# A fused transformer layer on 8 cores: the feed-forward epilogue is moved between engines, and two preparation steps are moved in the program order

### Which function is being tuned?

```python
x = x + layernorm(attn(layernorm(x), W_qkv, W_out))
x = x + layernorm(ffn(layernorm(x), router_w, w1, b1, w2, b2))

# ffn, on rows xt of 1024 values, F = 4096
router_probs = softmax(xt @ router_w)                # 8 experts
p = top_k(router_probs, 2); p = p / sum(p)
combine = one_hot-weighted p                         # sums to p0 + p1 per row
out = (gelu(xt @ w1 + b1) @ w2 + b2) * sum(combine)
```

### Which lines change?

Three things change in the feed-forward. The bias add and the residual add of the epilogue move from VectorE to GpSimd (with a semaphore of their own, `gS`), and the multiplication by `sc4` moves from VectorE to ScalarE. `c_stats(gc + 1)` now stands before tile 0, and `c_pass1(gc + 1)` behind tile 3. The router's matmuls with their copies (until now behind block 6) and its softmax chain (until now behind block 14) become one function, called behind block 6.

```diff
-    ev_rtcp = {}
-
-    def c_pass2_mm(gc):
+    def c_pass2(gc):
         for t in range(4):
+            qt = gc * 4 + t
             bank = rt_banks[t % 2]
...
             mm_group(bank, mms, waits=list(ev_x2f_evac[(gc, t)]) + [ev_rw])
             r8 = rt8[:, t * 8:(t + 1) * 8]
             wrt = list(rt_slice_prev.get(t, ()))
-            ev_rtcp[(gc, t)] = read_bank(
-                "scalar", [bank],
-                lambda e, d=r8, b=bank: e.copy(d, b.ap[:, 0:8]),
-                waits=wrt, inc="sS")
-
-    def c_pass2_chain(gc):
-        for t in range(4):
-            qt = gc * 4 + t
-            r8 = rt8[:, t * 8:(t + 1) * 8]
-            ev_rt = ev_rtcp[(gc, t)]
+            ev_rt = read_bank("scalar", [bank],
+                              lambda e, d=r8, b=bank: e.copy(d, b.ap[:, 0:8]),
+                              waits=wrt, inc="sS")
             mxr = rsm[:, 0:1]
...
             if fc == 6:
-                c_pass2_mm(gc)
-            elif fc == 14:
-                c_pass2_chain(gc)
+                c_pass2(gc)
         cx2f_free[0] = E.ev("tS")
+        if gc + 1 < 4:
+            c_stats(gc + 1)
         for k in range(4):
...
-            ev_t1 = E.op("vector", lambda e: e.scalar_tensor_tensor(
-                eot[:, :], eot[:, :], 1.0, b2bc[:, :], ALU.mult, ALU.add),
-                waits=[ev_cp, ev_b2], inc="vS")
-            ev_t2 = E.op("vector", lambda e, k=k: e.tensor_scalar(
-                eot[:, :], eot[:, :], sc4[:, k:k + 1], None, ALU.mult),
-                waits=[ev_t1, ev_sc[qt]], inc="vS")
+            ev_t1 = E.op("gpsimd", lambda e: e.tensor_tensor(
+                eot[:, :], eot[:, :], b2bc[:, :], ALU.add),
+                waits=[ev_cp, ev_b2], inc="gS")
+            ev_t2 = E.op("scalar", lambda e, k=k: e.activation(
+                eot[:, :], eot[:, :], AF.Identity, scale=sc4[:, k:k + 1]),
+                waits=[ev_t1, ev_sc[qt]], inc="sS")
...
-            ev_ya = E.op("vector", lambda e, k=k: e.tensor_tensor(
+            ev_ya = E.op("gpsimd", lambda e, k=k: e.tensor_tensor(
                 yt[:, :], eot[:, :], x2rt[:, (k % 2) * H:(k % 2 + 1) * H],
-                ALU.add), waits=wadd, inc="vS")
+                ALU.add), waits=wadd, inc="gS")
...
-            if k == 0 and gc + 1 < 4:
-                c_stats(gc + 1)
-            if k == 2 and gc + 1 < 4:
-                c_pass1(gc + 1)
+        if gc + 1 < 4:
+            c_pass1(gc + 1)
```

More of the change, by code:

```diff
@@ L28 @@
 NDMA = 8
-SEM_NAMES = (["tS", "vS", "sS"]
+SEM_NAMES = (["tS", "vS", "sS", "gS"]
              + [f"dSy{i}" for i in range(NDMA)]
```

### Where does the old version spend its time?

One profiled execution on the slowest core, in us unless ns is written; L12 is line 12 of the kernel. 1 busy time (PEld: TensorE's weight loads), 2 busy tenths in 40 slices (PEclk: granted clock), 3 DMA queues, 4 the chain that ended last, 5 costly groups with the idle time before them and its releaser, 6 DMA issues.

```text
span 1864.4 us, 19379 instructions; the slowest of 8 cores (1842.2 to 1864.4 us)
## 1 busy us (share of the span) xinstructions
PE 1428.8 (77%) x6686; PEld 645.5 (35%) x6816; DVE 593.5 (32%) x1102; ACT 557.0 (30%) x1181; POOL 57.9 (3%) x101
## 2 busy tenths in 40 slices
PE   0488777788788878888888888737968786796697
PEld 0233333333333333333333333313433333342343
DVE  0443443553333333333333333322041132123103
ACT  0402210220122333333333333243353343343433
POOL 1000000000000000000000001010000000000000
PEclk9989899899999898888888888779989898998898
DMA  9322201110400101111101112959011003001002
GB/s 142 57 28 45 46 12 34 23 23 1 85 7 1 29 29 29 29 29 29 29 28 29 29 29 55 176 117 178 2 68 46 1 34 80 1 23 45 23 1 79
DMA packets 51617, 81.55 MB, mean 44 GB/s; under 512 B 19648, under 2 KB 27840, under 8 KB 51520
## 3 DMA queue, kind: packets, MB, share of 16 engines
q0 software_dynamic: 27280, 50.35, 15.4%
q1 hardware_dynamic: 24240, 29.94, 5.1%
HBM read 97.08 MB, written 20.97 MB: 63 GB/s over the span
## 4 chain that ended last, share of the span: by engine, by line
PE 60%; DVE 16%; ACT 8%; issue 8%; DMA 6%; DVEq 1%; ACTq 0%; POOL 0%; SPq 0%; POOLq 0%
PE pAll L185 29%; PE pAll L160 29%; DVE ptb L750 3%; DMA xgb<-xo 3%; DMA qs<-qstage 2%; DVE vt L496 2%; DVE xfg L439 1%; PE pAll L216 1%; DVE m L677 1%; DVE sm L374 1%; DMA qtile<-qs 1%; DVE sm L254 1%; ACT pbuf L688 1%; DVE eot L1205 1%; ACT diagb L730 1%
## 5 line engine op out<-in xcount | busy, mean ns | idle before, releaser
L160 PE MATMUL pAll<-x2f,w1b 128*128 128x512 bf16 x1002 | 232.8, 392 | 56.0 <-ACT h1g L1170 50.1
L160 PE MATMUL pAll<-kf,qtile 128*128 128x512 bf16 x1000 | 250.7, 406 | 18.1 <-ACT pbuf L688 7.9
L185 PE MATMUL pAll<-vt,ptb 128*128 128x512 bf16 x1000 | 223.7, 382 | 2.4 <-DVE ptb L750 0.9
L185 PE MATMUL pAll<-w2b,h1g 128*128 128x512 bf16 x1004 | 220.8, 379 | 5.5 <-ACT h1g L1170 4.6
L677 DVE TENSOR_REDUCE m<-pAll 128x1 f32<-128x512 f32 x128 | 88.5, 692 | 330.8 <-PE pAll L160 329.2
L160 PEld LDWEIGHTS pAll<-x2f,w1b 128*128 128x128 bf16 x1024 | 101.8, 100 | 185.6 <-issue 75.0
L688 ACT ACTIVATE pbuf<-pAll,nb 128x512 bf16<-128x512 f32 x128 | 87.4, 684 | 239.6 <-DVE nb L682 239.6
L160 PEld LDWEIGHTS pAll<-kf,qtile 128*128 128x128 bf16 x1024 | 104.9, 104 | 155.9 <-issue 57.7
L185 PEld LDWEIGHTS pAll<-vt,ptb 128*128 128x128 bf16 x1024 | 100.9, 99 | 123.6 <-issue 4.7
L185 PEld LDWEIGHTS pAll<-w2b,h1g 128*128 128x128 bf16 x1024 | 99.9, 98 | 125.5 <-issue 6.0
L185 PE MATMUL pAll<-wvb,xfg 128*128 128x512 bf16 x504 | 115.2, 379 | 35.9 <-DVE vt L496 35.5
(11 more groups left out here) (108 smaller groups left out, 1022.8 us busy)
## 6 DMA issues: line engine op xcount, KB each, us to landing
xrt<-xo POOLq DMA_DIRECT2D x16, 512.0 KB, 5.2
x2s<-x2t SPq DMA_DIRECT2D x16, 512.0 KB, 3.1
w1b<-w POOLq DMA_DIRECT2D x8, 1024.0 KB, 27.2
w2b<-w POOLq DMA_DIRECT2D x4, 2048.0 KB, 42.1
x2rt<-x2s SPq DMA_DIRECT2D x16, 512.0 KB, 4.1
y<-yt SPq DMA_DIRECT2D x16, 512.0 KB, 2.9
xgb<-xo POOLq DMA_DIRECT2D x16, 256.0 KB, 8.5
qs<-qstage POOLq DMA_DIRECT2D x16, 256.0 KB, 3.3
```

The lines of the kernel that those rows point to most:

```text
L160: return e.matmul(o(), l(), r(), start=st, stop=sp)
L185: return e.matmul(o(), l(), r(), start=st, stop=sp)
```

### How fast was the old version?

| | before |
|---|---|
| measured time, median of 2 (lowest to highest) | 1872.32 us (1870.01 to 1874.64) |
| the profiled execution, its own time / its span | 1865.9 us / 1864.4 us |
| TensorE matmul busy | 1428.8 us (77%) |
| VectorE / ScalarE / GpSimd busy | 593.5 / 557.0 / 57.9 us |
| start of the w2 matmuls of groups 0, 1, 2, 3 | 1335.20, 1488.29, 1642.26, 1795.48 us |
| one pass over `eot` on VectorE: bias / scale / sum / residual add | 1226 / 753 / 1220 / 1225 ns |
| one pass on ScalarE: copy from PSUM / square / normalise | 1009 / 1058 / 1241 ns |

### Faster or slower?

New time over old: 0.9768, so faster.

The changed kernel takes 1826.03 us (median of 11 runs, the lowest 1818.81) against 1868.88 us (median of 10, the lowest 1862.09). The ratio is 0.9768, with a 95% interval from 0.9745 to 0.9791: faster by 2.3%. It was forecast at 1826 us. In some executions of every kernel the cores of one die or of both show a lower granted clock and take longer; they are in the medians and ranges given here, but not in the ratios.

A forecast was written before the change was run, and what follows sets the result against it. TensorE was taken to set the feed-forward's pace, with a few stalls per group. Saving 46 us at changes of group and 4 us at the router, less 3 us at the end, gave 47 us less: 1826 us, range 1811 to 1848.

The forecast's parts named there:

- 46 us from the three changes of group: Feed-forward, between groups: TensorE's 28.6 us per change falls to 13 us, saving about 15.5 us, three times.
- 4 us from the router: Router chain, a TensorE stall of 9.3 us per group: it only moves, giving 1 us less per group.
- 3 us given back at the end: End of the kernel: two slower adds and a slower scale make it 3 us longer.
- a wait of about 7 us for the copies: Change of group: transposes wait behind tile 3's copy, GpSimd add, ScalarE scale and VectorE row sum, about 7 us with hand-overs.
- 6 us to the next w1 matmul: Change of group, after the wait: 5 us of transposes and 1 us for the last copy.
- right behind tile 3's row sum: VectorE's queue at the change of group: of tile 3's epilogue only the row sum, 1.2 us, is left before the transposes.
- 2.5 us for a GpSimd add: Epilogue: a GpSimd add takes twice VectorE's 1.23 us, with bounds of once and three times that.
- the assumed 1.24: Epilogue: the scale moved to ScalarE takes 1.24 us.
- The strongest case against: Epilogue: at 5.5 us per GpSimd add, chain 19 against 14 us of matmuls; about 1895 us. Slower by over 2%: chance 0.06.
- The router chain only moves; 1 us less per group: Router in the feed-forward: its 9.3 us stall changes place and each group takes 1 us less, 4 us in all.

### Why was the prediction right?

**The main cause.** Most of the gain comes from the order in which the next group's preparation stands between the epilogues, not from the engines' load. The feed-forward is measured here from its first w1 matmul to the end of the core's span, as the median of the 8 cores of one profiled execution. With the two preparation steps moved, and engines and router left as they were, it took 566.7 us against 598.3 us before and 553.6 us with the whole change: 31.6 of 44.7 us. Before, TensorE stood 15.8 us in the middle of the w2 matmuls and 5.5 us more behind them; in the new order it stands 10.3 us and in the whole change 6.0 us, each with 1.05 us for the last copy. Moving the residual add, the bias add and the scale to other engines gave 9.9 us on top of the new order, and the router in one piece 3.2 us. The 9.9 us are a difference: putting bias add and scale back on VectorE gained another 6.3 us, so the residual add alone is worth about 16 us in the new order (an estimate: 9.9 + 6.3). This too is a matter of what stands ahead of the copies in VectorE's queue.

**The sum held, term by term.** The forecast had 46 us from the three changes of group, 4 us from the router and 3 us given back at the end. In the traces the distances between the starts of the w2 phases shrank from 153.1, 153.7 and 153.4 us to 138.5, 137.4 and 137.1 us, 47.2 us together with three of the four router stalls; the first group's w1 phase got 0.3 us shorter, and the end 2.7 us longer (13.5 to 16.2). That is 44.8 us against 47. With the changed kernel's router put back in two pieces the three distances shrank by 44.3 us, which is the measure of the 46. The measured times differ by 42.9 us. That the forecast of 1826 us met the median to a tenth of a microsecond is luck: it subtracted 47 us from 1872.3 us, the median of two runs, where ten runs gave 1868.9. A base 3.4 us too high and a gain 4 us too large cancelled.

**The change of group.** Forecast were a wait of about 7 us for the copies, then 6 us to the next w1 matmul. Measured from the end of the last w2 matmul (1388.4) were 6.9 us to the resumed transposes and 6.8 us more to the first w1 matmul (1402.15): 13.7 us where 28.6 us stood. VectorE's copies started right behind tile 3's row sum, as forecast, and ScalarE ended the normalising pass of that tile at 1398.6 us, before the w1 matmuls began. The transposes behind the wait ran at a granted clock of 0.50, the 1.2 GHz level, and took 5.5 us; before, at a mean of 0.66, they took 5.0 us.

**The unknown duration.** The forecast took 2.5 us for a GpSimd add of 128x1024 fp32 values, twice VectorE's 1.23 us. It takes 2.34 us, 1.9 times. The Trainium skill, "GPSIMD Engine Reference", section "Elementwise — side-by-side cycle accounting", states 1.96 times for 2048 values; the trace agrees. The scale on ScalarE takes 1.15 us against the assumed 1.24.

**Why it did not turn.** The strongest case against was a chain over the single buffer longer than a tile's matmuls, at 5.5 us per GpSimd add. The chain is 12.7 us and the tile 13.9 us. The margin is 1.2 us, so by this estimate an add of 3 us would have used it up.

**The weaker steps.** "The router chain only moves; 1 us less per group" was too much when the router was moved alone (598.4 us against 598.3) and about right in the new order (3.2 us in four groups). With it moved alone its stall shrank from 9.3 to 4.6 us, but 2.4 us appeared at its own matmuls and the 200 w1 matmuls behind them took 2.9 us longer (47.8 against 44.9 us in group 0).

**What the forecast did not see.** It said nothing of the loads, which GpSimd issues from the queue that the adds now share. In the change they do no harm, because the new order puts them ahead of the adds. With the engines changed alone the kernel was slower, ratio 1.0234 (1.0140 to 1.0328), feed-forward 637.6 us: GpSimd issues the loads of the next group's rows, and these then stood behind tile 0's residual add, so that ScalarE waited 10.4 us for them and the next epilogues were late. With the four load issues alone placed before tile 0 the same kernel took 606.8 us. The early place of `c_stats` in the change does two things, then: it keeps ScalarE's 13 us of statistics from between two epilogues (13.4 us when moved alone, and the wait fell from 15.8 to 10.0 us), and it keeps the loads ahead of the adds on GpSimd. The Trainium skill, "PSUM — Partial Sum Buffer", section "Engine vs sequencer instructions", states that the queue of GpSimdE is strict FIFO; the trace agrees, with the four issues at 1370.90 us right behind an add that began at 1368.61.

**A part of the change that costs time.** With bias add and scale back on VectorE the feed-forward took 547.3 us, 6.3 us less than with the whole change, and TensorE waited 4.48 instead of 6.01 us. These two passes stand in front of the row sum, which stands in front of the transposes' copies on VectorE, so making them slower lengthens the wait. Only the residual add stands behind the LayerNorm, and only its removal from VectorE shortens it: 10.27 us with the new order alone, 4.48 us with the residual add moved as well, the router in one piece and the other two passes left on VectorE. The router has little part in it: with all three passes moved the wait was 6.01 us with the router in one piece and 6.29 us with the router as before.

### What carries over to other kernels?

When a stage's last epilogue and the next stage's first copies share an engine, list what stands in that engine's queue between the data and the copy: an instruction at the far end of a long chain (here the residual add) is the one to move away, and the ones at its head should stay on the fastest engine. Put work for the next stage that needs nothing of the epilogue ahead of the epilogues, under the matmuls, not between them. Before an engine that so far only issues DMAs is given arithmetic, look at which loads will stand behind it.

### What did the runs show that was not expected?

- The feed-forward takes the same on all eight cores (552.9 to 554.6 us in the changed kernel), while the point at which it starts scatters by 20 us (1244.2 to 1264.2 us) and in other executions reaches from 1232.1 to 1287.5 us. Differences of a few microseconds in a late stage are read from the length of that stage, not from the whole time.
- After like waits the clock came back at unlike times. Behind the GELU wait of 4.2 to 4.5 us, the four w1 blocks took 8.54 us at a granted clock of 0.80 (core 4 of the kernel before) and 9.76 us at 0.72 (core 1 with `c_stats` moved alone). That is 1.2 us at one stall, and may be part of why moving `c_stats` alone gave 13.4 us where the waits inside the w2 matmuls shrank by 17 (three times 5.8); no run isolated it.
